# Set-up of a recurrent and expert kernel: transfers, bias products and gate signs in another order

### Which function is being tuned?

```python
mod = (silu(c) @ wmod).reshape(4, 6, 1, 256)          # c: 4 x 256
sa, ca, ga, sb, cb, gb = mod[:, 0], ..., mod[:, 5]
ga = (2 * (ga >= 0) - 1) * maximum(abs(ga), 0.25)
gb = (2 * (gb >= 0) - 1) * maximum(abs(gb), 0.25)
h = layernorm(x) * (1 + ca) + sa                      # x: 4 x 2048 x 256
x = x + ga * attn(h)
h = layernorm(x) * (1 + cb) + sb
x = x + gb * ffn(h)

def attn(x):
    x = x @ W_in + b_in
    gate_x, gate_a = sigmoid(x @ W_gx + b_gx), sigmoid(x @ W_ga + b_ga)
    log_a = -8.0 * gate_a * softplus(a_param)
    a, scale = exp(log_a), sqrt(1 - exp(2 * log_a))
    h = scan(h = a * h + scale * gate_x * x)           # along the 2048 rows
    return h @ W_out + b_out

def ffn(x):                                            # 8 experts, hidden size 1024
    probs = softmax(x @ gate_w)
    g, m = top_k(probs.T, 512)                         # 512 rows of each batch for each expert
    return scatter_add(m, g * (gelu(x[m] @ w1) @ w2)).astype(bfloat16)
```

### What was edited?

The transfers are issued in another order and from other queues: the four bias columns, the score weights and the output bias move from ScalarE's queue to SyncE's, and the second x group waits for the first. On VectorE the spread of silu(c) and the low part of W_in move behind the first gate biases, and softplus is cut in two, around the column copies. On TensorE the products for ln2 move behind the gate products of step 1, the gate rows ga to step 2, and gb behind the score products, which now use psO. ScalarE copies the gate rows out of psum (keep_rows). VectorE signs one batch at a time: ga of batch 0 in step 2, of the others in steps 5 to 7, and gb in the expert part. GpSimd fills pick.

```diff
                                  allow_slow_non_contiguous=True).then_inc(s_c, 16)
                 load_x(0)
                 load_mod("ln1", 0, 2)
+                for n, v in (("a", a_param), ("in", b_in), ("gx", b_gx), ("ga", b_ga)):
+                    sp.dma_start(bcol[n][:], v.rearrange("(k p) -> p k", p=P), allow_slow_non_contiguous=True).then_inc(s_b, 16)
+                sp.wait_ge(r_x[0], 16)
+                load_x(1)
                 load_mod("ln2", 3, 2)
-                load_x(1)
                 load_mod("ga", 2, 1)
+                sp.dma_start(G_raw[:], gate_w.rearrange("(k p) n -> p k n", p=P)).then_inc(s_w["gate"], 16)
                 sp.dma_start(W_raw["out"][:], W_out.rearrange("(k p) n -> p k n", p=P)).then_inc(s_w["out"], 16)
+                sp.dma_start(bout_bc[:], b_out.rearrange("(o n) -> o n", o=1).to_broadcast([P, D])).then_inc(s_bo, 16)
                 load_mod("gb", 5, 1)
 
                 acc_flat = [t.rearrange("(p r) d -> p (r d)", p=P) for t in acc_dram]
...
                 pool.memset(over_d[:], 1.0 / D).then_inc(s_one, 1)
+                pool.memset(pick[:].bitcast(F32), 0.0).then_inc(s_one, 1)
+                pool.wait_ge(s_one, 7)
+                for row in (0, 64):
+                    pool.memset(pick[row:row + 1].bitcast(F32), 1.0).then_inc(s_one, 1)
 
...
                 for n, w in (("in", W_in), ("ga", W_ga), ("gx", W_gx)):
                     act.dma_start(W_raw[n][:], w.rearrange("(k p) n -> p k n", p=P)).then_inc(s_w[n], 16)
-                for n, v in (("a", a_param), ("in", b_in), ("gx", b_gx), ("ga", b_ga)):
-                    act.dma_start(bcol[n][:], v.rearrange("(k p) -> p k", p=P), allow_slow_non_contiguous=True).then_inc(s_b, 16)
-                act.dma_start(G_raw[:], gate_w.rearrange("(k p) n -> p k n", p=P)).then_inc(s_w["gate"], 16)
-                act.dma_start(bout_bc[:], b_out.rearrange("(o n) -> o n", o=1).to_broadcast([P, D])).then_inc(s_bo, 16)
                 act.wait_ge(s_c, 16 * KD)
                 act.activation(silu_c[:], cT[:], ACT.Silu).then_inc(s_silu, 1)
                 act.wait_ge(s_w["in"], 16)
...
 
+                def keep_rows(n, out):
+
+                    act.wait_ge(s_row, n)
+                    act.activation(out[:], psO[:].rearrange("p h (q d) -> p (h q) d", d=D), ACT.Copy).then_inc(s_rk, 1)
+
                 for s in range(1, LAST + 1):
                     _, c_, _, _, e_ = stages(s)
                     if c_ is not None:
                         hi_z(c_)
+                    if s == 2:
+                        keep_rows(1, ga_bc)
+                    if s == 3:
+                        keep_rows(2, gb_bc)
                     if e_ is not None:
                         keep_x1T(e_)
                     if c_ is not None:
...
                     dve.tensor_tensor(lo[:], full, hi[:].bitcast(F32), ALU.subtract).then_inc(s_lo, 1)
 
-                def signed(ps, out, steps, n):
-
-                    dve.wait_ge(s_row, n)
-                    dve.tensor_scalar(g_sign[:], ps, 0.0, 2.0, ALU.is_ge, ALU.mult).then_inc(steps, 1)
-                    dve.tensor_scalar(g_mag[:], ps, -1.0, MOD_MIN, ALU.mult, ALU.max).then_inc(steps, 1)
-                    dve.wait_ge(steps, 2)
-                    dve.tensor_tensor(g_mag[:], ps, g_mag[:], ALU.max).then_inc(steps, 1)
-                    dve.wait_ge(steps, 3)
-                    dve.scalar_tensor_tensor(out=out[:], in0=g_sign[:], scalar=-1.0, in1=g_mag[:],
-                                             op0=ALU.add, op1=ALU.mult).then_inc(steps, 1)
-                    dve.wait_ge(steps, 4)
+                def sign_ga(b):
+
+                    ga = ga_bc[:, b, :]
+                    at = 7 * b
+                    dve.wait_ge(s_rk, 1)
+                    dve.tensor_scalar(g_sign, ga, 0.0, 2.0, ALU.is_ge, ALU.mult).then_inc(s_ga, 1)
+                    dve.tensor_scalar(g_mag, ga, -1.0, MOD_MIN, ALU.mult, ALU.max).then_inc(s_ga, 1)
+                    dve.wait_ge(s_ga, at + 2)
+                    dve.tensor_tensor(g_mag, ga, g_mag, ALU.max).then_inc(s_ga, 1)
+                    dve.wait_ge(s_ga, at + 3)
+                    dve.scalar_tensor_tensor(out=ga, in0=g_sign, scalar=-1.0, in1=g_mag, op0=ALU.add,
+                                             op1=ALU.mult).then_inc(s_ga, 1)
+                    dve.wait_ge(s_ga, at + 4)
+                    dve.wait_ge(s_bo, 16)
+                    dve.tensor_tensor(g_mag, ga, bout_bc[:], ALU.mult).then_inc(s_ga, 1)
+                    dve.wait_ge(s_ga, at + 5)
+                    dve.tensor_copy(bias_hi[:], g_mag).then_inc(s_ga, 1)
+                    dve.wait_ge(s_ga, at + 6)
+                    dve.tensor_copy(bias_rows[0:64, b, :], bias_hi[0:64].bitcast(F32))
+                    dve.tensor_tensor(bias_rows[64:128, b, :], g_mag[64:128], bias_hi[64:128].bitcast(F32),
+                                      ALU.subtract).then_inc(s_ga, 1)
+                    dve.wait_ge(s_ga, at + 7)
 
                 def scale_w_out(b):
 
...
                 def setup_first():
-                    dve.wait_ge(s_silu, 1)
-                    dve.tensor_copy(spread[:], silu_c[:].unsqueeze(3).to_broadcast([P, KD, B, P])).then_inc(s_spr, 1)
                     dve.wait_ge(s_wt, 1)
                     dve.tensor_copy(WinT[:], psT[:, :, 0:D]).then_inc(s_wte, 1)
-                    lo_weights(1, Wu[0], Wu[1], W_raw["in"][:])
                     stats1(0)
                     dve.wait_ge(s_b, 16 * 4)
                     step(dve.tensor_scalar(ap["neg"][:], bcol["a"][:], -1.0, None, ALU.mult))
                     step(dve.tensor_tensor(ap["abs"][:], bcol["a"][:], ap["neg"][:], ALU.max))
                     dve.tensor_scalar(half_bgx[:], bcol["gx"][:], 0.5, None, ALU.mult)
                     dve.tensor_scalar(half_bga[:], bcol["ga"][:], 0.5, None, ALU.mult)
+                    softplus_first()
                     norm1(0)
+                    cols = psO[:, 0, 0:4 * B].rearrange("p (j m b) -> p j b m", j=2, m=KD)
+                    dve.wait_ge(s_mod, 1)
+                    dve.tensor_copy(sa[:], cols[:, 0]).then_inc(s_kept, 1)
+                    dve.tensor_scalar(ca1[:], cols[:, 1], 1.0, None, ALU.add).then_inc(s_kept, 1)
+                    lo_weights(2, Wa[0], Wa[1], psA[:, :, 0:D])
+                    dve.wait_ge(s_mod, 2)
+                    dve.tensor_tensor(bias_u[:], psO[:, 1, 0:KD * B].rearrange("p (m b) -> p b m", m=KD),
+                                      bcol["in"][:].unsqueeze(1).to_broadcast([P, B, KD]), ALU.add).then_inc(s_bu, 1)
+                    softplus_last()
+                    lo_weights(3, Wx[0], Wx[1], psX[:, :, 0:D])
+
+                def softplus_first():
+
                     dve.wait_ge(s_exp, 1)
                     step(dve.tensor_scalar(ap["u"][:], ap["exp"][:], 1.0, None, ALU.add))
                     step(dve.tensor_scalar(ap["um"][:], ap["u"][:], -1.0, None, ALU.add))
                     step(dve.tensor_scalar(ap["zero"][:], ap["um"][:], 0.0, None, ALU.is_equal))
                     step(dve.tensor_tensor(ap["den"][:], ap["um"][:], ap["zero"][:], ALU.add))
                     step(dve.reciprocal(ap["rec"][:], ap["den"][:]))
+
+                def softplus_last():
+
                     dve.wait_ge(s_exp, 2)
                     step(dve.tensor_tensor(ap["num"][:], ap["ln"][:], ap["zero"][:], ALU.add))
                     step(dve.tensor_tensor(ap["l1"][:], ap["num"][:], ap["rec"][:], ALU.mult))
...
                     step(dve.tensor_scalar(decay[:], ap["sp"][:], -GATE_C / 2, None, ALU.mult))
                     step(dve.tensor_scalar(decay2[:], ap["sp"][:], -GATE_C, None, ALU.mult))
                     assert done[0] == 13
-                    lo_weights(2, Wa[0], Wa[1], psA[:, :, 0:D])
-                    lo_weights(3, Wx[0], Wx[1], psX[:, :, 0:D])
-                    cols = psO[:, 0, 0:4 * B].rearrange("p (j m b) -> p j b m", j=2, m=KD)
-                    dve.wait_ge(s_mod, 1)
-                    dve.tensor_copy(sa[:], cols[:, 0]).then_inc(s_kept, 1)
-                    dve.tensor_scalar(ca1[:], cols[:, 1], 1.0, None, ALU.add).then_inc(s_kept, 1)
-
-                def setup_biases():
-
-                    dve.wait_ge(s_mod, 2)
-                    dve.tensor_tensor(bias_u[:], psO[:, 1, 0:KD * B].rearrange("p (m b) -> p b m", m=KD),
...
+                def gate_biases():
+
                     dve.wait_ge(s_bp, 1)
                     for n, (half, out) in enumerate(((half_bga, half_ba), (half_bgx, half_bx))):
                         at = psO[:, 1, 16 * (n + 1):16 * (n + 1) + KD * B].rearrange("p (m b) -> p b m", m=KD)
                         dve.scalar_tensor_tensor(out=out[:], in0=at, scalar=0.5,
                                                  in1=half[:].unsqueeze(1).to_broadcast([P, B, KD]),
                                                  op0=ALU.mult, op1=ALU.add).then_inc(s_bg, 1)
+
+                def score_weights():
+
```

(147 more changed lines are left out.)

### What did one profiled run look like?

The page is one execution under the profiler, slowest core; times in us unless marked ns, Lnnn a source line. Parts: engine busy times, 40 slices in busy tenths (PEclk is TensorE's granted clock), DMA queues, the critical chain, the costliest instruction groups (busy, mean ns, idle before and its releaser), DMA issues.

```text
span 1171.7 us, 18741 instructions
## 1 busy us (share of the span) xinstructions
PE 1075.5 (92%) x6986; PEld 949.9 (81%) x6986; DVE 741.6 (63%) x1711; ACT 756.4 (65%) x1194; POOL 428.3 (37%) x384
## 2 busy tenths in 40 slices
PE   6579999999974999999999999999999999999993
PEld 5467878777863889988899889998999899988883
DVE  3658887989865788877545445545453554446665
ACT  2337666557615788776776677667776776676661
POOL 1012221212131345454443545454445453543542
PEclk8779998999976999999999999999999999999997
DMA  6004534221016545455522433334234432378971
GB/s 220 0 1 132 178 125 113 80 62 55 30 55 71 144 115 150 118 118 143 120 52 43 106 59 88 78 69 96 51 79 82 82 85 45 60 194 252 276 276 79
DMA packets 88443, 122.45 MB, mean 105 GB/s; under 512 B 17057, under 2 KB 74017, under 8 KB 87329
## 3 DMA queue, kind: packets, MB, share of 16 engines
q1 hardware_dynamic: 61456, 83.96, 22.4%
q0 software_dynamic: 24576, 36.37, 17.3%
q10 hardware_dynamic: 2320, 0.93, 0.3%
HBM read 78.96 MB, written 42.27 MB: 103 GB/s over the span
## 4 chain that ended last, share of the span: by engine, by line
PE 58%; DVE 6%; ACT 2%; issue 2%; POOL 1%; DMA 0%; POOLq 0%; ACTq 0%; DVEq 0%
PE psum L1763 29%; PE psum L1788 26%; PE psum L1739 2%; DVE w_raw L1609 1%; DVE hidT L1655 1%; DVE scratch L1613 1%; PE psum L420 1%; DVE w L1603 1%; ACT rows_in L1559 1%; ACT hf L1582 1%; POOL out_x L1489 1%; DVE place L402 0%; ACT acc L1541 0%; DVE res_t L1613 0%; DMA out_x<-scratch 0%
## 5 line engine op out<-in xcount | busy, mean ns | idle before, releaser
L1763 PE MATMUL psum<-w,hidT 128*128 128x256 f32 x3072 | 374.7, 284 | 11.7 <-DVE hidT L1655 11.7
L1763 PEld LDWEIGHTS psum<-w,hidT 128*128 128x128 f32 x3072 | 367.1, 192 | 13.4 <-DVE hidT L1655 13.1
L1788 PE MATMUL psum<-xT,w 128*128 128x512 f32 x1536 | 372.1, 398 | 0.3 <-DVE xT L1642 0.3
L1655 DVE TENSOR_TENSOR hidT<-hf,hidT 128x512 fp32r<-128x512 f32 x256 | 175.5, 692 | 265.9 <-ACT hidT L1586 265.7
L1788 PEld LDWEIGHTS psum<-xT,w 128*128 128x128 f32 x1536 | 285.8, 190 | 59.5 <-DVE xT L1642 0.7
L1461 POOL DMA_INDIRECT ffn_rows<-rows_y,idx_cur x120 | 205.4, 1711 | 229.5 <-issue 167.5
L440 POOL DMA_INDIRECT rows_in<-x_rows,idx_cur x128 | 138.3, 1081 | 187.2 <-DVE idx_cur L413 157.1
L1530 ACT ACTIVATE rows_y<-psum,g_cur 128x256 f32<-128x256 f32 x128 | 53.7, 469 | 190.7 <-PE psum L1763 190.7
L1586 ACT ACTIVATE hidT<-hf 128x512 fp32r<-128x512 f32 x256 | 161.8, 632 | 8.1
L1582 ACT ACTIVATE hf<-psum 128x512 f32<-128x512 f32 x256 | 150.6, 588 | 22.7 <-PE psum L1788 13.6
L760 ACT ACTIVATE ta<-psum,half_ba 128x512 f32<-128x512 f32 x32 | 20.3, 684 | 103.7 <-PE psum L1111 103.7
(11 more groups left out here) (201 smaller groups left out, 1252.1 us busy)
## 6 DMA issues: line engine op xcount, KB each, us to landing
w_raw<-in_L_ffn_w SPq DMA_DIRECT2D x30, 1024.0 KB, 6.0
x_rows<-x SPq DMA_DIRECT2D x16, 516.0 KB, 3.8
x_buf<-in_L_attn_x SPq DMA_DIRECT2D x16, 512.0 KB, 5.9
ffn_rows<-scratch SPq DMA_DIRECT2D x8, 1024.0 KB, 8.3
w_raw<-ffn_rows SPq DMA_DIRECT2D x16, 512.0 KB, 8.9
scratch<-x_rows SPq DMA_DIRECT2D x12, 512.0 KB, 6.8
out_x<-scratch SPq DMA_DIRECT2D x12, 512.0 KB, 4.4
rows_in<-x_rows,idx_cur POOLq DMA_INDIRECT x136, 2.9
```

Source lines behind the costliest of these rows:

```text
L1655: dve.tensor_tensor(hidT[1][:, m, :], hf[m % HF][:], hidT[0][:, m, :].bitcast(F32), ALU.subtract).then_inc(f_hl, 1)
L1763: ins = pe.matmul(y_tile(u, t), hidT[qs][:, k, t * P:(t + 1) * P], w2_s[n % 2][qm][:, k, :], start=(x_ == 0), stop=(x_ == len(terms) - 1))
L1788: ins = pe.matmul(H_bank[m % 4], w1_s[n % 2][qs][:, k, m * P:(m + 1) * P], xT[qm][:, k, :], start=(x_ == 0), stop=(x_ == len(terms) - 1))
```

### How fast was the old version?

| | |
|---|---|
| time, median of 3 | 1168.9 us |
| profiled execution, its own time | 1173.53 us |
| its span | 1171.7 us |
| PE busy | 1075.5 us (92%) |
| DVE busy | 741.6 us (63%) |
| ACT busy | 756.4 us (65%) |
| POOL busy | 428.3 us (37%) |
| mean granted TensorE clock | 0.951 |

### Faster or slower?

Run time went down by 1.6%.

The kernel after takes 1151.63 us (median of four, 1150.06 to 1154.08) against 1168.84 (median of four, 1168.67 to 1169.73). That is 17.2 us less by the medians. The ratio is 0.9844, with a 95% interval of 0.982 to 0.9869, which is 18.2 us less, between 15.3 and 21.0. The profiled executions took 1173.53 us before and 1154.08 after, 4.7 and 2.5 us over these medians, so what follows from the traces (spans of 1171.7 and 1152.3 us, 19.4 apart) need not add up to the 17.2. The forecast, 1152 us with a range of 1146 to 1159, holds. Its terms hold less well than their sum.

What follows compares the result with a forecast made beforehand. The prediction took the start to be bound by a chain, not an engine's throughput. Gains of 6.5, 9.5 and 3.5 us sum to 19.5; less 2 and 0.5 given back, net about 17: 1152 us, range 1146 to 1159.

Steps and rivals of the forecast that it cites:

- That the start is a chain whose loss is never caught up: First two steps: bound by a chain, not engine throughput; TensorE later busy 29.76 of 30 us, so gains reach the end.
- First piece: Ahead of the first gate product: modulation columns leave, scale columns and bias sums stop queueing; product at about 21.5 us, 6.5 earlier.
- Second piece: Gap of 13.39 us before group 1's gate product: sign work of all four batches leaves the path, about 9.5 us gained.
- Third piece: Between groups 1 and 2: second sign block and 5.69 us gap go, ScalarE copies and score products stay; about 3.5 us.
- Sum of the pieces: The three gains at the start of the kernel added together: 19.5 us, before anything given back.
- Given back by the late sign blocks: Steps 5 to 7: three batches signed, roughly 3 us of VectorE each, mostly absorbed by its free 5.3 in 30; 2 us lost.
- The signs of the second gate in the expert stage: Expert stage: signing the second gate there gives back 0.5 us.
- The bias columns on the same queue behind x and the modulation weights: Head, slower case: late bias columns hold softplus and first normalisation, losing what gaps return; part of about 1172 us, slower 0.02.
- Each late sign block stalling TensorE in full: Steps 5 to 7, same slower case: no late block is absorbed; part of ending at about 1172 us, slower 0.02.

Runs made afterwards that it cites:

- each kernel of the table: Kernels before and after, and four follow-ups: late signs left out (1143.14 us), all signs ahead of the gated product (1158.55), transfers as before (1153.71), only new gate-row handling (1162.93).
- the signs alone: Kernel before with only the new gate-row handling (ScalarE copies, signs per batch, GpSimd fills pick), old transfers and other orders; 1162.93 us, ratio 0.9928.

### Why was the prediction right, and which terms were off?

The kernel became 17.2 us faster (1168.84 to 1151.63 us) where 17 were forecast. The lead, in what follows, is how much earlier a product starts than in the kernel before. The main cause: VectorE no longer signs the gate rows of all four batches ahead of the gated products (p_t) of the first two groups of rows. With the same kernel as after the change, but all sign blocks of the gate rows ga put back ahead of the first gated product, TensorE waited 14.62 us there again and the lead at the third gate product fell from 27.1 to 11.6 us. With the kernel before and only the new handling of the gate rows, the lead there was 13.7 us. Of the time, the new handling alone kept less, because it also brings the late sign blocks that give 7.2 us back: that kernel was 6.3 us faster by the medians, 8.4 by the ratio. The rest of the gain is the earlier head (the work ahead of the first gate product) and a higher TensorE clock; no run puts a part of the time on either.

*That the start is a chain whose loss is never caught up: right.* The lead of the change is 19.90 us at the gated product of group 6, 20.00 at that of group 15, the last, and 19.4 at the end of the profiled span.

*First piece, the head, 6.5 us forecast: 8.3 us.* The first gate product moved from 28.06 to 19.80 us. With the transfers alone put back, it started at 24.02 us, VectorE having waited for the bias columns until 12.80 us instead of 9.97. So in that profile about half of this piece is the order of the transfers, which the sum had hardly counted. The profile is of the slowest of that kernel's four executions, and in its median time (1153.71 us) the effect doesn't stand out of the spread. The other half, the order of the engines' lists, no run put back by itself.

*Second piece, TensorE's gap of 13.39 us ahead of the second gate product, 9.5 us forecast: 10.1 us.* The gap became 1.80 us, and the lead grew from 8.3 to 18.4 us.

*Third piece, from the second gate product (group 1) to the third (group 2), 3.5 us forecast: 8.8 us.* Here a term was mis-sized. The sum counted waits and left the products as long as before, and those durations were of a half-rate TensorE. The windows of the kernel before (stretch, length, busy of PE, PEld, DVE, ACT, POOL, granted clock, DMA), over the second gate product and over the score products:

```profile
56.70:61.50 4.80, 4.76 (x13) 3.77 (x14) 3.91 (x10) 0.00 (x0) 0.69 (x2) 0.59 0.00 0
76.00:81.00 5.00, 4.47 (x20) 4.34 (x20) 1.51 (x12) 0.00 (x0) 0.00 (x0) 0.50 0.00 0
```

and the same products in the kernel after:

```profile
38.00:41.00 3.00, 2.62 (x12) 2.18 (x13) 2.93 (x4) 0.00 (x0) 0.00 (x0) 1.00 0.00 0
46.70:49.00 2.30, 2.30 (x21) 2.20 (x19) 1.78 (x4) 1.86 (x3) 0.39 (x3) 1.00 0.00 0
```

Before, the granted clock there is 0.59 and 0.50, that is 1.2 GHz for most or all of the stretch, behind waits of 13.39 and 5.69 us; after, it is 1.00, 2.4 GHz, behind 1.80 us and no wait. The Trainium skill, "TensorE: Matmul & The Clock Gate", Part 1, says that an idle TensorE falls back to the lower of two clocks; these rows agree. The gate product went from 4.85 to 3.00 us, the score products from 3.58 to 1.85, their centring from 1.04 to 0.61 and the turn behind them from 1.94 to 1.04: 4.9 us, nearly the 5.3 by which the piece was too small. TensorE's waits in that stretch went from 6.26 us (5.69 and 0.57) to 2.95 (0.48 and 2.47), 3.3 less, about what was forecast for the whole piece. The clock followed the waits, though: with the kernel before and TensorE kept busy through 10.47 us of the gap ahead of the second gate product, 3.08 us of it were still empty, the gate product took 4.61 us, and the time was the same (ratio 0.9995).

*Sum of the pieces, 19.5 us forecast: 27.1 us.*

*Given back by the late sign blocks (the signs of batches 1 to 3, moved to steps 5 to 7), 2 us forecast: 7.2 us.* This is the step that failed. It reasoned that VectorE has 5.3 us free in 30, so that most of three blocks of about 3 us each is absorbed. The blocks' length was right (2.99 us). But the free time doesn't lie behind the blocks. Of VectorE's waits, only the one directly ahead of the gated product can absorb a block that stands in front of it, and in the kernel before those were 1.68, 0.29 and 0.35 us for the three groups. Three times 2.99 less 2.32 is 6.65 us; measured from group 2 to group 6 are 7.2. The block also stands ahead of the score rows, for which TensorE's next turn waits: 5.5 us of such waits between 90 and 170 us, 0.3 with the late blocks left out. Behind the second of these waits the granted clock was 0.52 and the turn took 1.89 us instead of 1.06, which may be the rest. Without the late blocks the lead stayed at 25.9 us from group 2 to group 6, and the kernel took 1143.14 us, its ratio to the kernel before (0.9761, 0.9726 to 0.9797) clear of that of the change (0.9844, 0.982 to 0.9869). Not all of that time is theirs: of the 11.9 us between the two profiled spans, 6.0 stand at group 6, and the rest came later, at a higher clock.

*The signs of the second gate in the expert stage, 0.5 us forecast:* the lead goes from 20.00 us to 19.4 over the rest of the span. That fits, but no run isolated it, and the clock moved leads by more than that in this part of other kernels.

The two errors, 7.6 us too little gained and 5.2 us too little given back, nearly cancelled, which is luck. The steps as measured add up to the 19.4 us of the profiled executions, and the medians differ by 17.2; that the forecast of 17 comes so near is luck too.

*The bias columns on the same queue behind x and the modulation weights, feared to hold the softplus:* the opposite happened; they were there at 9.97 us instead of 12.51. *Each late sign block stalling TensorE in full, feared with it:* this came nearly true, with 7.2 us lost for 9.0 us of blocks.

### What carries over to other kernels?

Free time of an engine in a busy-time window says little of what it can absorb at one place: look for the wait that ends directly behind the place where the work is put, and count only that, for the engine itself and for every engine that waits on what stands behind the new work. When a gap on TensorE closes, the products behind it may also run at the other clock, so take their durations from a stretch that ran at the full clock, not from the stretch behind the gap. Work that is needed by batch only can be split; its parts cost little where a wait is long enough to hold them, which the blocks of steps 5 to 7 didn't find, and no run here tried another place for those.

### What did the runs show of the hardware beyond that?

Cutting a VectorE operation on two tensors into four made it dearer. In the kernel before, the product of the gate rows with the output bias on 128x1024 elements took 1.22 us; in the kernel after, the same step on 128x256 takes 0.42 us, 1.68 for four. The steps on one tensor and constants show no such loss: 1.23 us, read from psum, against four of 0.28 to 0.29 from ScalarE's copy of the rows. The Trainium skill, "VectorE: DVE Perf Modes", in the section on the TRN2 errata, gives (N+151)/0.96 ns for an fp32 add of two tensors; by that an estimate for 256 and 1024 elements is 424 and 1224 ns, and the traces agree.

The clock behind one and the same wait is not the same in every run. The turn of the probabilities waits 2.70 to 2.71 us for VectorE in all eight profiles; the input product that follows it took 5.03 us in the kernel before and 5.47 in the kernel after, but 4.58 us without the late signs. The product ahead of it, the scores, took 3.05, 2.38 and 1.86 us. The granted clock over these products is 0.58, 0.58 and 0.74. That is most of the 1.7 us by which the lead of the kernel without the late signs grew from group 6 to group 15.

The last projection shows it again. It waits 2.18 us for VectorE in each kernel of the table. In the kernel before, in the kernel after and in two others, the granted clock over its first tiles is 0.50 and a tile takes 1.91 us; without the late signs, and with all signs ahead of the gated product, it is 1.00 and a tile takes 1.02 us. In these two the second input product of the expert part also runs at 1.00, in 3.01 us instead of 4.47 to 4.60. This is where their leads grew behind group 15 (27.55 to 31.3 us, 13.39 to 17.2). With the signs alone, the product after these took 3.35 us instead of 4.97, most of what that lead grew by (6.67 to 9.0). What set the clock there no run shows. Differences of 2 to 4 us between two kernels' times, like these, can come from it.
